# Softmax totals from a column of ones beside each head's values, in a six-layer windowed-attention kernel on eight cores

**Profiler page.** How to read it: one execution, slowest core, us unless ns; L and a number is a source line. 1 busy time by engine, 2 the same in 40 slices (tenths; PEclk the granted TensorE clock), 3 DMA queues, 4 the chain that set the end, 5 groups by cost and what they waited for, 6 DMA issues and landing times.

```text
span 526.6 us, 20025 instructions; the slowest of 8 cores (521.6 to 526.6 us)
## 1 busy us (share of the span) xinstructions
PE 491.2 (93%) x7966; PEld 420.7 (80%) x7966; DVE 409.0 (78%) x721; ACT 424.8 (81%) x918; POOL 309.2 (59%) x288
## 2 busy tenths in 40 slices
PE   4758799999999999999999999999999898989995
PEld 1546698999989999898998999989998786845554
DVE  3777599899998999988999899998999644443343
ACT  3455489888988889988899888998888776699995
POOL 5665487855797559885588765896755100006640
PEclk9959899999999999999999999999999998989999
DMA  6935433334554333453334543335532200000000
GB/s 166 213 95 136 112 86 102 92 108 109 85 124 124 109 98 82 125 151 85 112 71 120 154 115 88 80 100 155 141 98 57 69 3 1 1 2 1 0 2 10
DMA packets 28283, 47.14 MB, mean 90 GB/s; under 512 B 5152, under 2 KB 7072, under 8 KB 28192
## 3 DMA queue, kind: packets, MB, share of 16 engines
q1 hardware_dynamic: 28192, 45.87, 34.4%
HBM read 20.29 MB, written 0.13 MB: 39 GB/s over the span
## 4 chain that ended last, share of the span: by engine, by line
PE 29%; POOL 29%; issue 29%; ACT 5%; DVE 4%; DMA 2%; SPq 1%; POOLq 0%; ACTq 0%; DVEq 0%
POOL qk L1373 14%; POOL qk L1379 8%; POOL w_split L1353 6%; DMA raw<-in_wqkv 2%; PE ps_s L545 2%; PE ps_s L419 2%; PE ps_f L460 2%; PE ps_o L557 2%; PE ps_f L437 2%; POOL table L1366 2%; PE ps_s L395 2%; PE ps_gg L557 1%; PE ps_gg L545 1%; PE ps_gg L496 1%; PE ps_gg L334 1%
## 5 line engine op out<-in xcount | busy, mean ns | idle before, releaser
L1373 POOL TENSOR_TENSOR qk<-products 128x512 f32<-128x512 f32 x96 | 122.4, 1286 | 69.2 <-DVE xs_low L1019 67.2
L1379 POOL TENSOR_TENSOR qk<-qk,rnorm 128x512 f32<-128x512 f32 x96 | 98.4, 1044 | 39.0 <-ACT rnorm L762 35.7
L1071 DVE TENSOR_TENSOR products<-ps_gg,table 128x1024 f32<-128x1024 f32 x71 | 85.0, 1216 | 2.1 <-ACT square L753 1.7
L711 ACT ACT_TABLE_LOAD x53 | 68.0, 1283 | 1.7 <-PEq L1493 0.7
L1392 POOL TENSOR_TENSOR v_block<-v_block 128x514 f32<-128x514 f32 x21 | 24.3, 1155 | 74.3 <-ACT v_block L886 73.2
L1077 DVE TENSOR_REDUCE norm<-square 128x8 f32<-128x512 f32 x96 | 62.9, 676 | 0.9 <-ACT square L753 0.8
L1353 POOL TENSOR_TENSOR w_split<-raw,w_split 128x512 fp32r<-128x512 f32 x36 | 46.1, 1283 | 10.3 <-ACT w_split L735 10.3
L332 PE MATMUL ps_gg<-w_split,xs_high 128*128 128x512 f32 (+1 forms) x139 | 50.5, 363 | 0.7 <-issue 0.6
L753 ACT ACTIVATE square<-ps_gg 128x512 f32<-128x512 f32 x71 | 42.2, 594 | 7.7 <-PE ps_gg L334 7.7
L437 PE MATMUL ps_f<-oT,tail 128*128 128x128 f32 x384 | 48.3, 280 | 0.0
L419 PE MATMUL ps_s<-v_block,pT 128*32 128x128 f32 (+1 forms) x1824 | 47.3, 257 | 0.0
(11 more groups left out here) (246 smaller groups left out, 1264.6 us busy)
## 6 DMA issues: line engine op xcount, KB each, us to landing
v_block<-v SPq DMA_DIRECT2D x144, 128.0 KB, 2.4
raw<-in_wqkv SPq DMA_DIRECT2D x42, 256.0 KB, 4.6
tail<-in_tail SPq DMA_DIRECT2D x24, 272.0 KB, 4.5
v_block<-v SPq DMA_DIRECT2D x84, 64.0 KB, 2.0
v_block<-v_block SPq DMA_DIRECT2D x2, 512.0 KB, 9.7
qks<-in_qks SPq DMA_DIRECT2D x6, 128.0 KB, 5.7
tail<-in_last SPq DMA_DIRECT2D x4, 176.0 KB, 3.4
rope<-in_rope SPq DMA_DIRECT2D x1, 512.0 KB, 7.6
```

Of the source, the lines that this page charges most:

```text
L711: nc.scalar.preload_act_table_set(name)
L1071: nc.vector.tensor_tensor(products[:, c, :, :].rearrange("p k (h e) -> p k h e", e=E), heads(bank_of(s, c)).unsqueeze(1).to_broadcast([P, ...
L1373: nc.gpsimd.tensor_tensor(split(qk[:, c, :]), split(products[:, c, 0, :]), split(products[:, c, 1, :])[:, :, ::-1, :], ALU.add).then_inc(a ...
L1379: nc.gpsimd.tensor_tensor(part, part, rnorm[:, s % 2, c, :].unsqueeze(2).to_broadcast([P, 8, E]), ALU.mult).then_inc(scaled[c], 1)
```

**Timings so far.**

- time, median of 3 runs: 526.85 us (525.9 to 542.29)
- profiled execution, its own time: 528.78 us
- its span, slowest core: 526.6 us (cores 521.6 to 526.6)
- PE (TensorE matmul) busy: 491.2 us, 93%
- DVE (VectorE) busy: 409.0 us, 78%
- ACT (ScalarE) busy: 424.8 us, 81%
- POOL (GpSimd) busy: 309.2 us, 59%

**Task.**

```python
def local_attention(q, k, v):          # windows of 32 queries, 64 keys each
    sim = jnp.einsum('bhwie,bhwje->bhwij', bq, bk2) * QK_SCALE
    sim = jnp.where(mask, -jnp.finfo(sim.dtype).max, sim)
    attn = jax.nn.softmax(sim, -1)
    out = jnp.einsum('bhwij,bhwje->bhwie', attn, bv2)
    ...
for i in range(DEPTH):
    x = attn_layer(shift_tokens(x), Wqkv[i], ...) + x   # qkv, norms, rotation, local_attention, Wo
    x = ffn_layer(shift_tokens(x), ...) + x             # layer norm, gated gelu
```

**Patch.** A column of ones stands beside each head's 64 values in `v` and `v_block`, so a head has 65 columns (`SEEN`) and a head pair 130. The product with the turned exponents then holds each head's sum in its 65th column. VectorE's `sum_weights` goes, and `invert_totals` reads the sums from PSUM, behind the weighing, and stands later in VectorE's order. The 16 heads lie 86 elements apart (`APART`), six in a bank, so that they take the three banks s0, s1 and g0. Four uses of banks change with that: query chunk 0 is projected into f0 (g1 before), turned chunk 0 goes to g1 (g0 before), and the last part's key products swap g0 and g1 for the first tile.

```diff
+SEEN = E + 1
+SIDE = PAIRS * SEEN
+APART = 86
...
-        v, v_block = sb("v", [P, 2, INNER]), sb("v_block", [P, 2, WINDOWS, INNER])
+        v, v_block = sb("v", [P, 2, 2 * SIDE]), sb("v_block", [P, 2, WINDOWS, 2 * SIDE])
...
-        ps_s = ctx.enter_context(nc.psum_tensor("ps_s", [P, 2 * CHUNK], F32))
-        ps_gg = ctx.enter_context(nc.psum_tensor("ps_gg", [P, 3 * CHUNK], F32))
+        ps_sg = ctx.enter_context(nc.psum_tensor("ps_sg", [P, 5 * CHUNK], F32))
+        ps_s, ps_gg = ps_sg[:, 0:2 * CHUNK], ps_sg[:, 2 * CHUNK:5 * CHUNK]
...
-        PROJECTS, TURNS = ("g1", "g2", "o", "g2", "o", "g2"), ("g0", "o", "o", "g1")
+        PROJECTS, TURNS = ("f0", "g2", "o", "g2", "o", "g2"), ("g1", "o", "o", "g1")
...
+        key_bank = lambda t, g: f"g{g if t else 1 - g}"
...
+        def weighed_heads(rows, h, n=1, lo=0, hi=SEEN):
+            return ps_sg[rows, APART * h:APART * (h + n)].rearrange("p (h e) -> p h e", e=APART)[:, :, lo:hi]
...
                     if g == 0:
                         pe.wait_ge(v_in[s % 2], 16 * v_dmas(s))
                         claim("s", S["o_scaled"], s + 1)
+                    else:
+                        reader["g0"] = (S["o_scaled"], s + 1)
...
-                                last = nc.tensor.matmul(heads(ps_s[W * w:W * w + W, P * pair + E * z:P * pair + E * (z + n)]), pT[:, pair, W * w:W * w + W], values[:, w, pair, z:z + n, :],
+                                last = nc.tensor.matmul(weighed_heads(slice(W * w, W * w + W), 2 * pair + z, n), pT[:, pair, W * w:W * w + W], values[:, w, pair, z:z + n, :],
...
-                    nc.scalar.activation(v[:, s % 2, z * CHUNK:(z + 1) * CHUNK], bank_of(s, 4 + z), ACT.Copy).then_inc(v_kept[z], 1)
+                    nc.scalar.activation(heads(v[:, s % 2, z * SIDE:(z + 1) * SIDE], SEEN)[:, :, 0:E], heads(bank_of(s, 4 + z)), ACT.Copy).then_inc(v_kept[z], 1)
...
+                    nc.vector.memset(v[:, :, :].rearrange("p a (j e) -> p a j e", e=SEEN)[:, :, :, E:SEEN], 1.0).then_inc(S["ones_beside"], 1)
...
-                def sum_weights(s):
-                    dve.wait_ge(S["exp_done"], s + 1)
-                    nc.vector.tensor_reduce(total[:, s % 2, :], heads(probs[:, s % 2, :]), AX_X, ALU.add).then_inc(S["total_done"], 1)
...
-                    dve.wait_ge(S["total_done"], s + 1)
-                    nc.vector.reciprocal(rtotal[:, s % 2, :], total[:, s % 2, :]).then_inc(S["rtotal_done"], 1)
+                    dve.wait_ge(weighed[1], s + 1)
+                    nc.vector.reciprocal(rtotal[:, s % 2, :].unsqueeze(2), weighed_heads(slice(0, P), 0, H, E, SEEN)).then_inc(S["rtotal_done"], 1)
...
-                    nc.vector.tensor_tensor(heads(o_rows[:, :]), heads(ps_s[:, :]), rtotal[:, s % 2, :].unsqueeze(2).to_broadcast([P, H, E]), ALU.mult).then_inc(S["o_scaled"], 1)
+                    nc.vector.tensor_tensor(heads(o_rows[:, :]), weighed_heads(slice(0, P), 0, H, 0, E), rtotal[:, s % 2, :].unsqueeze(2).to_broadcast([P, H, E]), ALU.mult).then_inc(S["o_scaled"], 1)
...
-                    at(sum_weights, p - 2)
                     in_last(normal_keys, p - 5)
-                    at(invert_totals, p - 2)
                     at(next_shift, p - 3)
                     at(scale_centered, p - 3)
                     at(rotate, p, 2)
                     at(sum_squares, p, 3)
+                    at(invert_totals, p - 2)
                     at(add_bias, p - 3, 1)
                     at(rotate, p, 3)
                     at(scale_output, p - 2)
```

More of the change, by code:

```diff
@@ L98, in program @@
         qT, kT = sb("qT", [P, PAIRS, P]), sb("kT", [P, PAIRS, W + T])
-        v, v_block = sb("v", [P, 2, INNER]), sb("v_block", [P, 2, WINDOWS, INNER])
+        v, v_block = sb("v", [P, 2, 2 * SIDE]), sb("v_block", [P, 2, WINDOWS, 2 * SIDE])
         top, probs = sb("top", [P, 2, H]), sb("probs", [P, 2, 2 * CHUNK])
-        total, rtotal = sb("total", [P, 2, H]), sb("rtotal", [P, 2, H])
+        rtotal = sb("rtotal", [P, 2, H])
         pT, o_rows, oT = sb("pT", [P, PAIRS, P]), sb("o_rows", [P, INNER]), sb("oT", [P, PAIRS, P])
@@ L154, in program @@
         S = {n: sem(n) for n in (
-            "set_up floor_done constants_done decayed gamma_done m_mm drive_done scanned m_mixed ln_mean ln_cent ln_sq ln_var ln_logged ln_rstd xa_ready x_in_done "
-            "split_high split_low table_done scored top_done subtracted exp_done total_done rtotal_done "
+            "set_up ones_beside floor_done constants_done decayed gamma_done m_mm drive_done scanned m_mixed ln_mean ln_cent ln_sq ln_var ln_logged ln_rstd xa_ready x_in_done "
+            "split_high split_low table_done scored top_done subtracted exp_done rtotal_done "
             "o_scaled attended centered squared_c var_done var_logged rstd_done normed shift_kept bias_done gates_done values_done gelu_done gated_done down_done out_done "
@@ L265, in _ @@
                 for z in range(2):
-                    rows, other = slice(E * z, E * z + E), slice((1 - z) * CHUNK, (2 - z) * CHUNK)
+                    rows, other = slice(E * z, E * z + E), slice((1 - z) * SIDE, (2 - z) * SIDE)
                     sp.dma_start(v_block[rows, 1, :, other], v_block[rows, 0, :, other]).then_inc(D["stored"], 16)
@@ L272, in window_values @@
                     for z in range(2):
-                        part = slice(z * CHUNK, (z + 1) * CHUNK)
+                        part = slice(z * SIDE, (z + 1) * SIDE)
+                        if s == 0 and z == 0:
+                            sp.wait_ge(S["ones_beside"], 1)
                         sp.wait_ge(v_kept[z], s + 1)
@@ L413, in weigh @@
                         claim("s", S["o_scaled"], s + 1)
-                    values = v_block[:, s % 2].rearrange("p w (z j e) -> p w j z e", z=2, e=E)
+                    else:
+                        reader["g0"] = (S["o_scaled"], s + 1)
+                    values = v_block[:, s % 2].rearrange("p w (z j e) -> p w j z e", z=2, e=SEEN)
                     for pair in range(4 * g, 4 * g + 4):
@@ L492, in key_products @@
                     pe.wait_ge(S["a_scaled"], t + 1)
-                    b = claim(f"g{g}", S["n_kept"], 2 * t + g + 1)
+                    b = claim(key_bank(t, g), S["n_kept"], 2 * t + g + 1)
                     for k in range(4):
@@ L833, in square_keys @@
                     after(act, S["n_norm2"], 2 * t + g - 1)
-                    nc.scalar.activation(key_squares[:, g, :], bank[f"g{g}"], ACT.Square).then_inc(S["n_sq"], 1)
+                    nc.scalar.activation(key_squares[:, g, :], bank[key_bank(t, g)], ACT.Square).then_inc(S["n_sq"], 1)
                 def keep_values1(t, g):
@@ L1209, in keep_keys @@
                         dve.wait_ge(S["gamma_done"], 2)
-                    nc.vector.tensor_tensor(k1T[g][:, t, :].rearrange("p (k n) -> p k n", n=P), bank[f"g{g}"].rearrange("p (k n) -> p k n", n=P),
+                    nc.vector.tensor_tensor(k1T[g][:, t, :].rearrange("p (k n) -> p k n", n=P), bank[key_bank(t, g)].rearrange("p (k n) -> p k n", n=P),
                                             gamma[:, 4 * g:4 * g + 4].unsqueeze(2).to_broadcast([P, 4, P]), ALU.mult).then_inc(S["n_kept"], 1)
```

**Effect.** Change in run time: +1.7%.

| | before | after |
|---|---|---|
| time, median | 526.61 us (4 runs) | 535.96 us (4 runs) |
| ratio, with 95% interval | | 1.0166 (1.0116 to 1.0215) |
| profiled execution, its own time | 528.78 us | 535.58 us |
| its span, slowest core | 526.6 us | 533.4 us (cores 528.6 to 533.4) |
| mean span of the 8 cores | 524.5 us | 531.2 us |

A forecast was written before the change was run, and what follows sets the result against it. The prediction took TensorE to bound the kernel from 95 to 405 us and summed 526.85 + 0.7 (wider weighing) + 6.3 (projection's wait) - 2 (relief outside that stretch) = 531.9, say 531.5 us, between 523 and 539.

The forecast's parts named there:

- TensorE bounds the kernel from 95 to 405 us, and VectorE does not: In one 30.00 us stretch there, TensorE was busy 29.63 us and VectorE 27.00; a pass takes about 16 us.
- VectorE's saved time becomes idle time ahead of its wait for ScalarE's deviation: In a steady pass, the 1.21 us reduction saved on VectorE, 29 us in all, starts nothing behind that wait earlier.
- 130 columns and not 128 cost 0.7 us in all: TensorE's weighing of 1.96 us grows by 1.6%, which is 0.03 us a pass.
- The projection into f0 waits about 0.3 us in each of 21 passes, 6.3 us: Query chunk 0's projection on TensorE, due at 251.03 us, must wait for ScalarE's gelu to finish reading f0 at 251.31.
- About 2 us come back before 95 us and behind 405 us: TensorE has idle time in these outer parts, so VectorE's relief may give about 2 us there.
- Nothing else wants g0 between the weighing and the scaled output: The third bank of the weighed values is not wanted by others in that stretch, so no wait arises there.
- the 539 us case: Late projection also delays rotated chunks through GpSimd; each pass pays twice, 0.6 us; slower by over 2% had chance 0.15.
- the 525 us case: Idle time already in the trace, 0.37 us in 30, swallows the projection's wait: about 525 us; no separate chance given.

**Why the prediction was right, and where its terms were off.**

The kernel became 1.66% slower (ratio 1.0116 to 1.0215, about 8.7 us; 535.96 us median), where 531.5 us had been forecast, within 523 to 539 us. The main cause is that the projection of query chunk 0 was moved into PSUM bank f0, where TensorE has to wait until ScalarE's gelu has read the bank. With that one bank moved and nothing else, the kernel took 534.69 us (ratio 1.0139). With everything of the change but its banks (the weighed values squeezed into two banks by overlapping columns, the others as before) it took 527.05 us (1.0006), and with the changed kernel's gelu reading elsewhere 528.53 us (1.0026).

- *TensorE bounds the kernel from 95 to 405 us, and VectorE does not.* Right. With only VectorE's 1.21 us reduction a pass left out, 29 us of work, the kernel took 526.6 us against 526.8 us (ratio 0.9969 to 1.0016), while 0.42 us of wait on TensorE made a steady pass 0.45 us longer (15.81 to 16.26 us between the starts of chunk 0's projection).
- *VectorE's saved time becomes idle time ahead of its wait for ScalarE's deviation.* Right: in 19 passes that wait grew by 26.5 us, from 7.3 to 33.8 us, and what left the stretch ahead of it was 27.7 us.
- *130 columns and not 128 cost 0.7 us in all.* Right: TensorE's busy time for the weighing went from 47.3 to 47.9 us.
- *The projection into f0 waits about 0.3 us in each of 21 passes, 6.3 us.* The mechanism was right and the term was sized too small; that its sum lies within about 1 us of what the move cost is in part luck, as one loss was taken for passes that differ. The prediction took the gelu's end less the old start, 0.28 us. It left out that TensorE starts 0.14 us after the reader has ended, so a steady pass loses 0.42 us. In the first pass of a layer the gelu starts later, behind VectorE's new bias, and TensorE's step from its turn of chunk 1 to this projection grows by 0.73 us; but 0.20 us of that are given back, as the next projection no longer waits for VectorE's read of bank g2. In one pass of four nothing is lost, as the turn ahead is held up by GpSimd for longer. That is 2 x 0.42 + 0.53 = 1.37 us a layer where 4 x 0.3 = 1.2 us had been reckoned. Over 22 passes the step itself grew by 8.6 us (8.2 to 16.8 us); less 0.20 us in each of six layers it is 7.4 us. The move alone cost 1.39%, which is 7.3 us.
- *About 2 us come back before 95 us and behind 405 us.* Not seen. With everything but the changed banks the ratio was 1.0006 (0.9983 to 1.0028), and with the reduction alone left out 0.9993; neither differs from 1. This is the larger part of the miss: 2 us too much gained, and about 1 us too little lost in the wait. What is left of the distance to the measured time, about 1 us, lies within the interval (2.6 us either way).
- *Nothing else wants g0 between the weighing and the scaled output.* Right: between 95 and 405 us TensorE's waits in the changed kernel name only the gelu and GpSimd, and with the gelu reading elsewhere the three-bank layout costs at most 0.5% over the kernel before.
- *The rivals.* A second wait in each pass, by way of the rotated chunks and GpSimd (the 539 us case), did not come: a steady pass grew by 0.45 us, the wait and 0.03 us of dearer weighing. Nor was the wait swallowed by idle time that the trace already had (the 525 us case), but for one pass in four and the 0.20 us in a layer's first pass.

The wait is there to keep the gelu's read and the projection's write apart. The Trainium skill ("PSUM — Partial Sum Buffer", section "PSUM bank collisions raise a hardware error") asks for a semaphore per bank and quadrant of 32 partitions, or simply per bank, and not per address, since a read and a write of two engines that meet there are an error. By that rule the gelu's last read of f0 has to end before the projection's first write. No run here left out this wait, so the collision itself is not shown by them.

The Trainium skill ("TensorE: Matmul & The Clock Gate", section "Step-by-step: what each phase is for") also says that weight loads may be pulled ahead while matmuls "stay in program order". The trace agrees: in the steady pass no matmul that stands behind the waiting projection ran in its place, and those behind it started later by the same 0.42 us.

**What to carry to other kernels.**

When a tuned in-order schedule is short of one PSUM bank, price the bank before the work that is saved: find the last reader of the bank that is borrowed instead, take its end plus the hand-over to the waiting engine (0.14 us here), do it for each kind of pass and not for one, and see whether a wait close behind shrinks by it. Work that is taken from an engine is worth nothing if the next thing in its queue waits for another engine anyway; look at the wait behind the removed instruction, not at the busy share. And compare starts of neighbouring instructions before and after: TensorE's busy time in 30 us went only from 29.63 to 29.57 us, while the wait cost about 1.4% of the kernel's time.

**What the runs showed of the hardware.**

Two things had not been expected. TensorE started the waiting matmul 0.14 us after the recorded end of ScalarE's read (254.95 to 255.09 us, and 0.15 us in a layer's first pass, 271.69 to 271.84 us), which turned a 0.28 us overlap into a 0.42 us loss. And ScalarE's gelu of 128x128 elements took 394 ns from a tile of SBUF and 365 ns from PSUM (48 instructions each on the same core of the two kernels), the function, the destination and the order being the same and only the source and its values another.
